# The Mamba layer's four batches written out as one pipeline, both scan directions in one step

**Trace summary.** How to read it: one execution, slowest core, us unless ns; L and a number is a source line. 1 busy time by engine, 2 the same in 40 slices (tenths; PEclk the granted TensorE clock), 3 DMA queues, 4 the chain that set the end, 5 groups by cost and what they waited for, 6 DMA issues and landing times.

```text
span 5269.1 us, 95794 instructions
## 1 busy us (share of the span) xinstructions
PE 4377.1 (83%) x38234; PEld 1845.2 (35%) x38234; DVE 3290.1 (62%) x4913; ACT 2818.4 (53%) x5188; POOL 1137.6 (22%) x1318
## 2 busy tenths in 40 slices
PE   4888867888876657745699999999999999999995
PEld 2333433434444424423123333333222222333343
DVE  4778434344533564553797777676798999776831
ACT  2667533132222222230386667776789888666761
POOL 2221011011000222222123323242211112232413
PEclk7999988788887666565799999999999999999997
DMA  2222010000000000000211011101011111111000
GB/s 80 54 55 55 2 35 21 2 20 9 13 1 7 0 0 1 0 0 27 49 45 38 14 38 20 38 14 38 14 45 44 44 32 33 38 20 38 14 2 17
DMA packets 100288, 133.85 MB, mean 25 GB/s; under 512 B 48194, under 2 KB 60994, under 8 KB 99348
## 3 DMA queue, kind: packets, MB, share of 16 engines
q1 hardware_dynamic: 99860, 127.92, 9.9%
HBM read 63.50 MB, written 54.00 MB: 22 GB/s over the span
## 4 chain that ended last, share of the span: by engine, by line
PE 41%; DVE 8%; ACT 2%; issue 1%; POOL 1%; DMA 0%; SPq 0%; POOLq 0%; DVEq 0%; ACTq 0%
PE ps L1058 14%; PE ps L1031 8%; PE ps L1088 6%; DVE stream_max_pieces L1236 6%; PE ps L1043 5%; PE ps L1135 5%; PE ps L1077 1%; PE ps L1083 1%; ACT stream_probs L1153 1%; PE ps L1107 0%; PE ps L1120 0%; DVE stream_stats L1292 0%; DVE stream_stats L1273 0%; ACT L1153 0%; SPq L1471 0%
## 5 line engine op out<-in xcount | busy, mean ns | idle before, releaser
L1236 DVE TENSOR_REDUCE stream_max_pieces<-ps 128x2 f32<-128x1024 f32 x1536 | 1808.8, 1216 | 415.7 <-PE ps L1043 410.6
L1153 ACT ACTIVATE stream_probs<-ps 128x512 f32<-128x512 f32 x3072 | 1655.6, 597 | 486.5 <-PE ps L1031 468.0
L1058 PE MATMUL ps<-stream_probs,stream_v 128*16 128x256 f32 x12288 | 986.4, 394 | 20.6 <-issue 19.9
L1043 PE MATMUL ps<-stream_k_stack,stream_q_stack 48*128 48x512 bf16 x3072 | 645.3, 394 | 97.9 <-DVE stream_max_pieces L1236 64.6
L1031 PE MATMUL ps<-stream_q_stack,stream_k_stack 51*128 51x512 bf16 x3072 | 657.2, 394 | 13.7 <-ACT stream_probs L1153 9.3
L683 DVE TENSOR_REDUCE alibi_max_pieces<-ps 128x2 f32<-128x1024 f32 (+3 forms) x384 | 355.4, 952 | 140.6 <-PE ps L528 131.3
L1058 PEld LDWEIGHTS ps<-stream_probs,stream_v 128*16 128x16 f32 x12288 | 202.8, 94 | 654.1 <-issue 431.9
L624 ACT ACTIVATE alibi_probs<-ps 128x512 f32<-128x512 f32 (+3 forms) x768 | 333.9, 492 | 177.5 <-PE ps L509 142.9
L1031 PEld LDWEIGHTS ps<-stream_q_stack,stream_k_stack 51*128 51x128 bf16 x3072 | 173.1, 93 | 724.3 <-ACT stream_probs L1153 581.9
L308 POOL CAST stream_negmax_parts<-stream_negmax_t 128x32 bf16<-128x32 f32 x96 | 20.3, 212 | 1442.0 <-DVE stream_negmax_t L1225 1404.2
L1088 PE MATMUL ps<-stream_x1T,stream_w 128*128 128x512 f32 x512 | 282.6, 642 | 0.0
(11 more groups left out here) (412 smaller groups left out, 5752.0 us busy)
## 6 DMA issues: line engine op xcount, KB each, us to landing
stream_q_terms_dram<-stream_q_parts SPq DMA_DIRECT2D x72, 256.0 KB
stream_k_terms_dram<-stream_k_parts SPq DMA_DIRECT2D x72, 256.0 KB
stream_q_stack<-stream_q_terms_dram SPq DMA_DIRECT2D x96, 192.0 KB, 3.8
stream_k_stack<-stream_k_terms_dram SPq DMA_DIRECT2D x96, 192.0 KB, 4.4
delta_v_shifted<-delta_v_padded SPq DMA_DIRECT2D x64, 158.0 KB, 3.5
alibi_q_terms_dram<-alibi_q_parts SPq DMA_DIRECT2D x24, 256.0 KB
alibi_k_terms_dram<-alibi_k_parts SPq DMA_DIRECT2D x24, 256.0 KB
alibi_q_stack<-alibi_q_terms_dram SPq DMA_DIRECT2D x32, 192.0 KB
```

The costliest lines, as they stand in the source:

```text
L1043: ins = e.matmul(c.ps[:, mbank(key) + r, :], qs[R, buf, pair, qt * P:(qt + 1) * P], ks[R, buf, pair, kh * 512:kh * 512 + 512], start=True, ...
L1058: ins = e.matmul(c.ps[32 * j:32 * j + 16, 7, Q], v[:, b % 2, kt, GH * g + j, :], pr[:, (u + j // 2) % RP, j % 2, Q], start=(n == 0 and k = ...
L1153: e.activation(pr[:, u % RP, r, :], c.ps[:, ebank(key), :], ACT.Exp, scale=SCALE).then_inc(s_ed, 1)
L1236: e.tensor_reduce(mx[:, j % 2, kh, 4 * pair + qt % 4, :], c.ps[:, mbank(key):mbank(key) + 2, :], AXX, ALU.max).then_inc(s_md, 1)
```

**Starting point.**

| what | value |
|---|---|
| median of 3 runs | 5271.6 us (5269.07 to 5281.68) |
| the profiled execution's own time | 5270.87 us |
| its span, first to last instruction | 5269.1 us |
| PE, DVE, ACT, POOL busy over the span | 4377.1, 3290.1, 2818.4, 1137.6 us |
| Mamba layer, from the end of the layer before to its last residual | 1697.2 to 2463.9 us |
| PE, DVE, ACT, POOL busy in it | 487.45, 394.45, 174.09, 169.55 us |
| mean granted clock in it, and over the span | 0.63, 0.87 |

**Task.**

```python
zxbcdt = einsum('bld,ed->ble', layernorm(x), W_in)        # z 256, xBC 512, dt 8 columns
dt = softplus(dt_both_directions + dt_bias)               # the second direction's half is reversed in time
xBC = silu(depthwise_conv(xBC, 7 taps) + conv_b)
x_og, BC = xBC[..., :256], xBC[..., 256:]                 # B and C of 64 states for each direction
def step(state, ins):                                     # scanned over 1024 positions, 4 heads of 64
    x_t, dt_t, B_t, C_t = ins
    state = state * exp(-exp(A_log) * dt_t) + x_t * B_t
    return state, sum(state * C_t)
y = shifted(y_forward) + shifted(y_backward) + x_og * (x_og @ fc_D + Dp)
y = norm_w * y / sqrt(mean(y * y) + eps) * silu(z)
x = x + y @ W_out
```

**Patch.** All four batches are written out in Python loops, without a register loop. A step now holds both directions: eight decay steps (one chunk, both directions, two banks) and a scan of seven state steps and seven outputs, with the state of both directions on 128 partitions (copied between two buffers), and both directions' rows of y in one instruction. The sums into y move from VectorE to POOL. The next batch's front (norm, projections, dt, z, taps) and the last batch's tail (diagonal term, squares, gate, transposes, output, residual) stand among the decay and scan steps: TAPS_AT says which of the 28 taps stand behind which of 8 + 8 steps. Buffers become double for this (zs, cs), conv_out has a buffer of its own, and banks 6 and 7 go round among transposes, tokens, intra and output (Ring). The gate is one instruction for each chunk in place of two over all of y, tokens are copied by 512 columns, and 15 products whose result is not used (turn_over) stand in TensorE's queue during the first batch's taps. The diff, cut to its core:

```diff
-    order = [(i, d) for i in range(NC_) for d in range(2)]
+    INTRA = (1, 6, 2, 5, 3, 4, 0, 7)
+    INTRA_AT = ((0, 1), (2, 3), (4, 5), (6,), (7,), (), (), ())
+    TAPS_AT = ((), (), (), (0, 3), (3, 6), (6, 9), (9, 12), (12, 14),
+               (14, 16), (16, 18), (18, 20), (20, 22), (22, 24), (24, 26), (26, 28), ())
...
     def tensor(e):
+        def turn_over(n):
+            for _ in range(n):
+                e.matmul(bank(7), c.ident[:, :], w[:, 0:4 * P], start=True, stop=True)
...
+        def decay(b, s):
+            n = NC_ * b + s
+            e.wait_ge(s_am, n + 1)
+            wait(e, s_ex, n)
+            if s == 0 and b:
+                e.wait_ge(s_stt, (NC_ - 1) * b)
+            for d in range(2):
+                m = e.matmul(bank(2 + d), tri[:, 1 - d, :], am[:, s % 2, d, :, :].rearrange("p h t -> p (h t)"), start=True, stop=True)
+            m.then_inc(s_d, 1)
...
+        def state(b, i):
+            n = (NC_ - 1) * b + i
+            e.wait_ge(s_xw, n + 1)
+            if i >= 2:
+                e.wait_ge(s_stt, n - 1)
+            else:
+                e.wait_ge(s_ex, NC_ * (b + 1))
+            for d in range(2):
                 lo = SN * d
+                m = e.matmul(c.ps[lo:lo + SN, 2 + i % 2, 0:SI], bnat[:, chunk(i, d), lo:lo + SN], xw[:, i % 2, side(i, d), :], start=True, stop=True)
+            m.then_inc(s_ds, 1)
...
+        def inter(b, i):
+            n = (NC_ - 1) * b + i - 1
+            e.wait_ge(s_stt, n + 1)
+            if i == 1:
+                e.wait_ge(s_gm, NC_ * (b + 1))
+            else:
+                e.wait_ge(s_yt, n)
+            for d in range(2):
+                lo = SN * d
+                t0 = chunk(i, d) * P + 2 * d
+                m = e.matmul(bank(4 + side(i, d), 0, SI), cs[lo:lo + SN, b % 2, t0:t0 + P], st[lo:lo + SN, (i - 1) % 2, :], start=True, stop=True)
+            m.then_inc(s_yp, 1)
...
+        def turned(b, q):
+            key = ("yT", b, q)
+            take(e, key)
+            e.wait_ge(s_yn, NC_ * b + 2 * (q + 1))
             for k in range(2):
+                for t in range(2):
+                    m = e.transpose(bank(lbank(key), k * SI + t * P, P), y[:, 2 * q + t, k * P:(k + 1) * P], c.ident[:, :])
+            m.then_inc(s_yT, 1)
...
+        for k in range(15, 27):
+            e.wait_ge(s_cv, k)
+            turn_over(1)
+        turn_over(3)
+        for b in range(B):
+            n = b + 1
+            for s in range(NC_):
+                decay(b, s)
+                products(b, s)
+                if n < B:
+                    if s == 1:
+                        normed(n)
+                    if s in (2, 3):
+                        project(n, s - 2)
+                    if s == 5:
+                        project_dt(n)
+                    if s == 6:
+                        project(n, 2)
+                if b:
+                    if s in (3, 4):
+                        turned(b - 1, 2 * (s - 3))
+                        turned(b - 1, 2 * (s - 3) + 1)
+                    if s == 5:
+                        out(b - 1, 0)
+                        out(b - 1, 1)
+                if s in (6, 7):
+                    for g in range(3):
+                        tokens(b, 3 * (s - 6) + g)
+                if s == 7:
+                    diag(b)
+            for s in range(NC_):
+                if s < NC_ - 1:
+                    state(b, s)
+                for k in INTRA_AT[s]:
+                    intra(b, k)
+                if n < B:
+                    if s == 1:
+                        project(n, 3)
+                    if s in (2, 4):
+                        project_z(n, (s - 2) // 2)
+                    if s == 6:
+                        sums(n)
+                if s:
+                    inter(b, s)
...
+    def scalar(e):
+        def decay(b, s):
+            n = NC_ * b + s
+            e.wait_ge(s_d, n + 1)
+            wait(e, s_m, n - 1)
+            e.activation(ex[:, s % 2, :, :, :].rearrange("p d h t -> p (d h t)"), flat(2), ACT.Exp).then_inc(s_ex, 1)
...
+        for b in range(B):
+            n = b + 1
+            decayed(b)
+            for s in range(NC_):
+                decay(b, s)
+                if b and s == 1:
+                    squares(b - 1)
+                if n < B:
+                    if s == 1:
+                        normed(n)
+                    if s in (2, 3):
+                        projected(n, s - 2)
+                    if s == 6:
+                        projected(n, 2)
+                if b and s in (3, 4):
+                    turned(b - 1, 2 * (s - 3))
+                    turned(b - 1, 2 * (s - 3) + 1)
+                if s in (6, 7):
+                    for g in range(3):
+                        tokens(b, 3 * (s - 6) + g)
+            if n < B:
+                softplus(n)
+            for s in range(NC_):
+                for k in INTRA_AT[s]:
+                    intra(b, k)
+                if n < B:
+                    if s == 0:
+                        activated(n, 0)
+                        activated(n, 1)
+                    if s == 1:
+                        projected(n, 3)
+                    if s in (2, 4):
+                        gate(n, (s - 2) // 2)
+                    if s == 4:
+                        activated(n, 2)
+                    if s == 7:
+                        activated(n, 3)
...
     def vector(e):
+        def weights(b, s):
+            n = NC_ * b + s
+            e.wait_ge(s_g, n + 1)
+            e.tensor_tensor(gm[:, s % 2, :, :], c.ps[:, 4:6, 0:P], tri[:, 0:2, :], ALU.mult).then_inc(s_gm, 1)
+            if s == 0 and b:
+                e.wait_ge(s_yi, NC_ * b)
+            e.wait_ge(s_ex, n + 1)
+            e.wait_ge(s_gm, n + 1)
+            e.tensor_tensor(mm[:, s, :, :, :], ex[:, s % 2, :, :, :], gm[:, s % 2, :, :].unsqueeze(2).to_broadcast([P, 2, SH, P]), ALU.mult).then_inc(s_m, 1)
...
+        def state(b, i):
+            n = (NC_ - 1) * b + i
+            if i == 0:
+                e.wait_ge(s_ds, n + 1)
+                wait(e, s_yp, n)
+                e.tensor_copy(st[:, 0, :], bank(2, 0, SI)).then_inc(s_stt, 1)
+            else:
+                old = st[:, (i - 1) % 2, :].rearrange("p (h q) -> p h q", h=SH)
+                new = st[:, i % 2, :].rearrange("p (h q) -> p h q", h=SH)
+                e.wait_ge(s_stt, n)
+                e.wait_ge(s_dec, 2 * (b + 1))
+                e.tensor_tensor(new, old, tot[:, i, :].unsqueeze(2).to_broadcast([P, SH, SP]), ALU.mult).then_inc(s_stm, 1)
+                e.wait_ge(s_ds, n + 1)
+                e.wait_ge(s_stm, (NC_ - 2) * b + i)
+                e.tensor_tensor(st[:, i % 2, :], st[:, i % 2, :], bank(2 + i % 2, 0, SI), ALU.add).then_inc(s_stt, 1)
...
+        def inter(b, i):
+            n = (NC_ - 1) * b + i - 1
+            e.wait_ge(s_yp, n + 1)
+            wait(e, s_ya, n - 1)
+            e.tensor_tensor(heads(yt[:, i % 2, :, :]), heads(c.ps[:, 4:6, 0:SI]), decays(i, "inter"), ALU.mult).then_inc(s_yt, 1)
...
+        def gated(b, first):
+            e.wait_ge(s_ri, b + 1)
+            e.wait_ge(s_zw, b + 1)
+            for t in range(first, first + HALF):
+                e.scalar_tensor_tensor(out=y[:, t, :], in0=y[:, t, :], scalar=ri[:, t:t + 1], in1=zs[:, b % 2, t, :], op0=ALU.mult, op1=ALU.mult).then_inc(s_yn, 1)
...
+        moments(0)
+        normed(0)
+        dt_first(0)
+        taps(0, 0, 2)
+        dt_second(0)
+        taps(0, 2, 28)
+        for b in range(B):
+            n = b + 1
+            for s in range(NC_):
+                weights(b, s)
+                if s == 0:
+                    if b:
+                        diag_added(b - 1)
+                    if n < B:
+                        moments(n)
+                if n < B and s == 1:
+                    normed(n)
+                if b and s in (3, 4):
+                    gated(b - 1, HALF * (s - 3))
+                if b and s == 5:
+                    residual(b - 1, 0)
+                    residual(b - 1, 1)
+                if n < B:
+                    taps(n, *(TAPS_AT[s] or (0, 0)))
+                if n < B and s == 5:
+                    dt_first(n)
+                if s == 7:
+                    diag(b)
+            for s in range(NC_):
+                if s < NC_ - 1:
+                    state(b, s)
+                if n < B:
+                    taps(n, *(TAPS_AT[NC_ + s] or (0, 0)))
+                    if s == 0:
+                        dt_second(n)
+                if s:
+                    inter(b, s)
...
+    def gpsimd(e):
+        def rates(b, s):
+            n = NC_ * b + s
+            if s == 0:
+                e.wait_ge(s_a, b + 1)
+            wait(e, s_d, n - 1)
+            e.tensor_tensor(am[:, s % 2, :, :, :], tri[:, 0:2, :].unsqueeze(2).to_broadcast([P, 2, SH, P]),
+                            a[:, 8 * s:8 * s + 8].rearrange("p (d h) -> p d h", d=2).unsqueeze(3).to_broadcast([P, 2, SH, P]), ALU.mult).then_inc(s_am, 1)
...
```

(35 more changed lines are left out.)

543 lines of the change are left out of this document (298 added, 245 removed).

**After the run.** Faster: a run takes 3.9% less time than it did.

The changed kernel takes 5062.8 us (5047.6 to 5067.5) against 5271.2, a ratio of 0.9612, 95% interval 0.9586 to 0.9637. The forecast was 5105 in a range of 5010 to 5210. The profiled execution took 5059.64 us, 211.2 less than that of before: 3.7 less ahead of the first normed x, 199.0 from there to the last residual of the Mamba layer, 8.5 in the layer behind it. So all but 12 us of the gain lie in the layer that was changed. The layers behind it, which no kernel here changes, took 2793.4 to 2807.5 us in the profiles that follow (2796.7 in this one), so their 8.5 are no more than their own spread.

The account below looks back on a forecast made before the run. No engine fills a batch's 187 us, so the layer is a relay bound by order and handoffs. Batches and tail, 185 + 2 x 138 + 115 + 25 = 601, are 166 under 766.7: 5270.9 - 166 = 5105 us, range 5010 to 5210.

Parts of the forecast that it names:

- Stages side by side as the source: Mamba layer: each engine carries its stage alone; putting stages side by side saves 166 us of 766.7.
- The rival without overlap: A wait keeps the next front behind the scan, a batch takes some 185 us as now: 5265; chance 0.04.
- Stage A: From the last but one scaled output to the next batch's normed x: 34 us, TensorE mostly idle, priced low.
- The wait: In Stage A, POOL's next-batch moments wait for VectorE ahead of the second rates, which start about 15 us behind the first.
- Stage B: Decay steps 2 to 7 with the next front and last tail: 48 us, upper clock level from the second projection on.
- Stage C: The scan: steps 0 to 2 TensorE's, 29 us; steps 3 to 6 VectorE's, 18; with 9 for POOL contention, 56.
- The 0.61 a microsecond: VectorE's loss per us of POOL work beside its taps; about 15 us of such work adds 9 us to Stage C.
- First batch: 68 us to the end of its taps, then 21, 40 and 56: 185 us.
- Last batch and tail: Last batch without a next front 68 and its scan at low clock 47, so 115 us; its tail 25.
- POOL in full: Rival: all 44 us of POOL's work, not 9, come on top of VectorE's pace: 5215; chance 0.12.
- High or low clock: Two rivals: 2.4 GHz kept throughout, 5015, chance 0.16; low clock in Stage B and Stage C, 5210, chance 0.12.
- Slower: Rival: TensorE bounds at 1.2 GHz and half-array pairs don't overlap, 195 us a middle batch: 5292; chance 0.04.

Follow-up runs that it names:

- stages apart: Against the changed kernel, next batch's front and this batch's tail queued behind the scan on each engine, steps themselves unchanged: 5169.0 us, ratio 0.9807.

**Why the prediction was right, and by how much not.**

- *Stages side by side as the source.* Right in direction, incomplete: 113.6 of 199 us; 85.4 come from the steps, above all from pairs that take the time of one product (17.2 of 22.5 us in batch 1, the scan). The sum held since the pairs were priced in it (1.2 low; 1.12 and 1.23 measured). The rival without overlap was mis-priced by it: 5265 forecast, 5169 when the stages stood apart.
- *Stage A.* 34 forecast, 32.7 measured; the second rates start 14.8 us behind the first, forecast 15. The wait was real, but removing it alone gave 4.2, and nothing in the end.
- *Stage B.* 48 and 47.9, clock 0.89 in it, with TensorE waiting for gate and dt as said. That the sum is this close is luck: up to the second projection it took 11.2 us (13.7 forecast), steps 3 and 4 then 12.4 (9.6), since decays and transposes there ran partly at the lower level (3.50 and 1.94 us) where the upper one was assumed.
- *Stage C.* The term that was mis-sized: 56 forecast, 45.6 measured, three times 10 us (the last scan, priced at 47, took 44.0), and with it 10.4 of the 11.8 us by which a middle batch was missed. Steps 0 to 2 took 26.3 (29 forecast). Steps 3 to 6 took 19.3, forecast 18 and 9 for POOL. By the taps (step 3 3.3 us for 2.1 alone, steps 4 and 5 3.75 for 2.60, step 6 3.08) POOL cost VectorE 4.0 us there; the rest of the steps took 15.3. The 0.61 a microsecond came from one stretch of taps, and 15 us of POOL's work were counted; in these steps it was 11.5 us, at 0.35 a microsecond, and POOL gave up as much as VectorE.
- *First batch.* 184.9 against 185, by chance: a scan 10 shorter, all else 10 longer, 4 of it taps beside the weighting (12.02 for 7.89).
- *Last batch and tail.* 106.9 and 23.0 against 115 and 25; its scan stayed at the lower level (0.55), as assumed.
- *POOL in full.* Against it stood the right row for a reason that was half right: where the two meet the lock is nearly whole, yet half of POOL's work (24 of 48.6 us in batch 1) lies beside waits of VectorE.
- *High or low clock.* Neither: 0.55, 0.89, 0.51 and 0.85, about as the forecast had placed the levels.
- *Slower.* Its sum was wrong: 232 + 2 x 195 + 128 + 28 is 778, not 788, so 5282 and not 5292. Nothing hangs on it.

What stays open is where the clock falls and rises next: the same scan took 37.5 or 47.2 us with the same work ahead of it.

**What to carry to other kernels.**

Price a pipeline stage by the chain that ends it, then look at the granted clock of the stages behind each saving: here 4 us taken from the turn came back as products at the lower level, and behind decay steps that had become 5 us shorter one scan lost 9.7. Read contention from both engines, and count only the part of POOL's own time that lies beside VectorE's work: of that VectorE lost 1.15 of 1.7 us by the taps of a scan step, 3.1 of 3.6 by the normed x, and 7.2 of 7.9 with the stages apart. A wait that costs nothing (9.4 us of VectorE's) may still stand in the way of moving work to where there is room; here that is argued, not shown.

**What the runs showed of the hardware.**

- Two products on different halves of the array, issued one after the other, take the time of one: 1.12 against 1.12 us (128x64, 256 columns) and 1.23 against 1.22 (64x128), at the lower level, in float32. With their number halved that is the 17 us that a scan gains without any overlap of stages.
- VectorE and POOL in SBUF exclude each other almost wholly: 15.4 us for 7.89 and 8.3 of work. Who gives way varies: the normed x lost 3.1 us beside 3.74 of POOL's rates, which lost nothing; in the scan both lost 1.1.
- A few dense products ahead of a scan of 64-column products let it begin at the upper level (26.6 us for 41.9 in the last batch), in 22 of the 24 scans of six kernels.
